# A four-layer graph network on one core: the last two pairs go graph by graph, layer 1's narrow set-up products stand behind the first dense ones, and loads and both ends are ordered anew

**Trace summary.** One profiled execution on the slowest core, in us unless ns is written; L12 is line 12 of the kernel. 1 busy time (PEld: TensorE's weight loads), 2 busy tenths in 40 slices (PEclk: granted clock), 3 DMA queues, 4 the chain that ended last, 5 costly groups with the idle time before them and its releaser, 6 DMA issues.

```text
span 607.6 us, 13118 instructions
## 1 busy us (share of the span) xinstructions
PE 593.6 (98%) x4256; PEld 560.4 (92%) x4256; DVE 519.8 (86%) x1964; ACT 462.5 (76%) x1369; POOL 313.1 (52%) x431
## 2 busy tenths in 40 slices
PE   7999999999999999999999999999999999999986
PEld 6999999999999999999999999999999999998874
DVE  4678999898888989988898898888988988979864
ACT  3567779777887877788788778788778787877855
POOL 4455545645554455555545556454554545544333
PEclk8899999999999999999999999999999999999999
DMA  7311111121012111111111121021112101110011
GB/s 227 111 45 36 28 60 45 62 62 62 29 53 62 45 62 60 63 41 40 62 45 62 62 63 56 24 62 53 53 53 71 59 13 36 44 36 27 29 42 36
DMA packets 24911, 33.10 MB, mean 54 GB/s; under 512 B 2822, under 2 KB 15756, under 8 KB 24844
## 3 DMA queue, kind: packets, MB, share of 16 engines
q1 hardware_dynamic: 24844, 32.27, 17.0%
HBM read 23.87 MB, written 8.39 MB: 53 GB/s over the span
## 4 chain that ended last, share of the span: by engine, by line
PE 89%; DVE 4%; ACT 3%; issue 1%; DMA 1%; POOL 1%; SPq 0%; POOLq 0%; DVEq 0%; ACTq 0%
PE psum L62 54%; PE psum L1514 7%; PE psum L1636 5%; PE psum L1625 5%; PE psum L1740 4%; PE psum L1801 2%; DMA w_setup<-setup_in 1%; PE psum L1689 1%; PE psum L1766 1%; PE psum L1775 1%; PE psum L1654 1%; PE psum L1707 1%; PE psum L1645 1%; PE psum L1730 1%; PE psum L1679 1%
## 5 line engine op out<-in xcount | busy, mean ns | idle before, releaser
L62 PE MATMUL psum<-w_hi,h_hi 128*128 128x258 f32 (+2 forms) x512 | 164.5, 337 | 1.0 <-ACT h_hi L1022 0.4
L62 PE MATMUL psum<-w_lo,h_hi 128*128 128x258 f32 (+2 forms) x512 | 158.9, 326 | 0.0
L62 PE MATMUL psum<-w_hi,h_lo 128*128 128x258 f32 (+2 forms) x512 | 117.1, 343 | 0.0
L62 PEld LDWEIGHTS psum<-w_hi,h_hi 128*128 128x128 f32 x512 | 97.2, 190 | 7.3 <-ACT h_hi L1022 1.8
L62 PEld LDWEIGHTS psum<-w_lo,h_hi 128*128 128x128 f32 x512 | 97.2, 190 | 4.3
L62 PEld LDWEIGHTS psum<-w_hi,h_lo 128*128 128x128 f32 x512 | 78.0, 190 | 3.1
L610 POOL TENSOR_TENSOR y<-y,w_all 128x512 f32<-128x512 f32 (+1 forms) x33 | 41.5, 1257 | 65.9 <-ACT y L1052 65.9
L587 POOL TENSOR_TENSOR rstd<-vareps,minus_half 128x2 f32<-128x2 f32 (+1 forms) x33 | 23.0, 698 | 70.8 <-DVE vareps L2618 70.3
L557 POOL TENSOR_TENSOR rstd<-vareps,minus_half 128x2 f32<-128x2 f32 (+1 forms) x33 | 26.5, 803 | 58.0 <-DVE vareps L2445 57.8
L2542 DVE SCALAR_TENSOR_TENSOR w_setup<-h,attention_rows 128x256 f32<-128x256 f32 x128 | 49.3, 437 | 0.3 <-ACT h L969 0.3
L550 POOL TENSOR_TENSOR xb<-x,value_bias 128x512 f32<-128x512 f32 (+1 forms) x33 | 42.0, 1275 | 12.7 <-DVE x L2422 9.4
(11 more groups left out here) (178 smaller groups left out, 1948.1 us busy)
## 6 DMA issues: line engine op xcount, KB each, us to landing
x<-x_in SPq DMA_DIRECT2D x32, 256.0 KB, 2.8
adjT<-adjT_in SPq DMA_DIRECT2D x64, 128.0 KB, 2.2
y_out<-y SPq DMA_DIRECT2D x31, 256.0 KB, 2.0
adj<-adj_in SPq DMA_DIRECT2D x32, 128.0 KB, 2.7
w_all<-weights_in SPq DMA_DIRECT2D x1, 770.0 KB, 8.6
w_all<-weights_in SPq DMA_DIRECT2D x1, 640.0 KB, 5.1
w_setup<-setup_in SPq DMA_DIRECT2D x1, 517.0 KB, 7.3
w_setup<-setup_in SPq DMA_DIRECT2D x1, 514.0 KB, 4.3
```

The lines of the kernel that those rows point to most:

```text
L62: last = pe.matmul(out, a, b, start=(start and n == 0), stop=(stop and n == len(steps) - 1))
```

**Timings so far.**

- time, median of 3 runs: 608.74 us (607.81 to 611.61)
- profiled execution, its time / its span: 609.39 / 607.6 us
- TensorE (PE) busy: 593.6 us, 98% of the span
- VectorE (DVE) busy: 519.8 us, 86%
- ScalarE (ACT) busy: 462.5 us, 76%
- GpSimd (POOL) busy: 313.1 us, 52%
- DMA: 33.10 MB, mean 54 GB/s
- chain that ended last: PE 89%, DVE 4%, ACT 3%

**Computes.**

```python
h = relu(layernorm(x))
# layer 0: attention with a multiplicative adjacency
q, k, v = h @ Wq.T + bq, h @ Wk.T + bk, h @ Wv.T + bv
w = adj * exp(q @ k.T);            x = x + (w / w.sum(2)) @ v
# layer 1: three hops with an attention transition
Xw = h @ Wv + bv;  sj, si = Xw @ aw[:d], Xw @ aw[d:]
a = adj * exp(leaky(sj_row + si_col + ab));  T = a / (a.sum(-1) + 1e-12)
x = x + relu(h @ Wk0 + bk0 + (T@h) @ Wk1 + bk1 + (T@T@h) @ Wk2 + bk2)
# layer 2: masked attention, softmax over axis 1
Wh = h @ W;  e = leaky(Wh @ a[:256] + (Wh @ a[256:]).T)
x = x + elu(softmax(where(adj > 0.5, e, -9e15), axis=1) @ Wh)
# layer 3: one softmax weight per node
q, k = split(h @ W_qk.T);  v = h @ W_v.T
w = softmax(sum(q @ k.T / 8 * adj, -1), over nodes);  x = x + w * v
```

**Modification.** Pair 30 is taken graph by graph as pair 31 is. At the start the fold of the query and key weights comes ahead of their bias products; the narrow products of layer 1's attention vectors (`do_attention_products`, 12 of them) move from ahead of pair 0's first dense product to behind its scores; loads are reordered accordingly. The loop bodies stay as they are, with two rounds fewer, and the calls of both ends come in another order on every engine. Some waits change their place with the order. The filling products change: two behind the warm-up and one between the first transposes at the start (before: one, behind pair 1's first products); 23 at the end (before: 33).

```diff
-STEADY_FROM, STEADY_TO = 9, 27
+STEADY_FROM, STEADY_TO = 9, 25
-HALVED = (31,)
+HALVED = (30, 31)
...
-        small = psum[:, 2]
-        small1 = psum[:, 3]
-        attention_sums = psum[:, 7].rearrange("p (v d) -> p v d", v=2)
-        warm = psum[:, 0]
+        small = psum[:, 0]
+        small1 = psum[:, 6]
+        attention_sums = psum[:, 2].rearrange("p (v d) -> p v d", v=2)
+        warm = psum[:, 2]
...
@@ the loads' stream, its start
             do_load_x(0)
+            do_load_value_row(0)
             do_load_setup0(0)
+            do_load_w0(0)
             do_load_x(1)
-            do_load_w0(0)
-            do_load_value_row(0)
+            do_load_w1(0)
+            do_load_adj1(0)
+            do_load_adjT0(0)
             do_load_setup1(0)
-            do_load_w1(0)
-            do_load_adjT0(0)
+            do_load_x(2)
+            do_load_w2(0)
             do_load_adjT0(1)
-            do_load_x(2)
...
```

More of the change, by code:

```diff
@@ L492, in _ @@
             do_store(29)
-            do_store(30)
+            do_store(30, half=0)
+            do_store(30, half=1)
             do_store(31, half=0)
@@ L690, in _ @@
                 do_xb(k - 1)
+            do_rstd1(21)
+            do_norm1_1(21)
+            do_norm1_0(21)
+            do_att0(22)
+            do_rstd0(24)
+            do_rstd3(18)
+            do_norm3_0(18)
+            do_norm3_1(18)
+            do_norm0_1(24)
+            do_out(17)
+            do_norm0_0(24)
+            do_xb(24)
+            do_rstd1(22)
+            do_rstd0(25)
+            do_rstd2(20)
+            do_norm0_1(25)
+            do_norm1_1(22)
+            do_norm1_0(22)
+            do_norm0_0(25)
+            do_rstd3(19)
+            do_norm3_1(19)
+            do_norm3_0(19)
+            do_att0(23)
+            do_out(18)
+            do_xb(25)
+            do_rstd2(21)
+            do_rstd0(26)
+            do_norm0_0(26)
             do_rstd1(23)
             do_norm1_0(23)
-            do_rstd0(26)
             do_norm1_1(23)
-            do_norm0_1(26)
             do_rstd3(20)
@@ L706, in _ @@
             do_norm1_1(24)
+            do_att0(25)
             do_rstd3(21)
@@ L812, in _ @@
             do_norm3_1(31)
-            do_out(30)
+            do_out(30, half=0)
+            do_out(30, half=1)
             do_out(31, half=0)
@@ L869, in do_keyq_out @@
                 cols = chosen(half, N)
+                if half is None and p == 0:
+                    act.wait_ge(s_key_vectors, p + 1)
                 act.wait_ge(s_keyq_lo, passed(p, half))
@@ L890, in do_exp0 @@
                 s = p % 2
-                if half is None:
-                    act.wait_ge(s_kbias, passed(p, half))
+                act.wait_ge(s_kbias, passed(p, half))
                 act.wait_ge(s_score0, passed(p, half))
@@ L918, in do_hop2_cols @@
                 g = chosen(half, 1)
-                act.wait_ge(s_hop2_lo, passed(p, half))
+                if half is None and p == 0:
+                    act.wait_ge(s_sij_halved, p + 1)
+                if half != 0:
+                    act.wait_ge(s_hop2_lo, passed(p, half))
                 last = act.activation(hop2_cols[:, s, :, g].rearrange("p v j -> p j v"), hop2[:, g, D:D + 2], ACT.Identity, bias=sij_half[:, 0:1])
@@ L945, in do_trans @@
                 s = p % 2
-                act.wait_ge(s_rowinv1, passed(p, half))
+                if half != 1:
+                    act.wait_ge(s_rowinv1, passed(p, half))
                 for j in graphs(half):
@@ L1205, in _ @@
                 do_negmean1(k - 3)
+            do_hi0(23)
+            do_elu_exp(18)
+            do_kbias(22)
+            do_val0_out(22)
+            do_trans(20)
+            do_exp3(17)
+            do_h0(23)
+            do_transT_up(20)
+            do_exp0(22)
+            do_hi1(21)
+            do_negmean3(18)
+            do_expcol3(17)
+            do_hop1_up(20)
+            do_leaky2(19)
+            do_scaled3(17)
+            do_exp2(19)
+            do_hi3(18)
+            do_keyq_out(23)
@@ new lines, in _ @@
+            do_hop2_cols(21)
+            do_att2(19)
+            do_hop2_up(21)
+            do_mixh_up(19)
+            do_vqk_out(18)
+            do_leaky1(21)
+            do_hi0(24)
+            do_exp1(21)
+            do_elu_exp(19)
+            do_negmean1(22)
+            do_negmean0(25)
+            do_h2(20)
+            do_trans(21)
+            do_kbias(23)
+            do_val0_out(23)
+            do_h0(24)
+            do_transT_up(21)
+            do_exp3(18)
+            do_hi1(22)
@@ new lines, in _ @@
+            do_negmean3(19)
+            do_hop1_up(21)
+            do_exp0(23)
+            do_leaky2(20)
+            do_expcol3(18)
+            do_hi3(19)
+            do_exp2(20)
+            do_hop2_cols(22)
+            do_scaled3(18)
+            do_att2(20)
+            do_leaky1(22)
+            do_exp1(22)
+            do_vqk_out(19)
+            do_mixh_up(20)
+            do_hop2_up(22)
+            do_keyq_out(24)
+            do_elu_exp(20)
+            do_kbias(24)
+            do_negmean0(26)
@@ L1422, in _ @@
-            do_hop2_up(30)
-            do_exp2(28)
-            do_leaky1(30)
-            do_att2(28)
-            do_exp1(30)
+            do_exp0(31, half=0)
+            do_expcol3(26)
+            do_leaky2(28)
+            do_negmean3(27)
+            do_val0_out(31, half=0)
+            do_hop1_up(29)
+            do_exp2(28)
+            do_kbias(31, half=1)
+            do_hi1(30, half=0)
+            do_exp0(31, half=1)
+            do_negmean1(30, half=1)
+            do_att2(28)
+            do_hi3(27)
@@ L1603, in do_val0_hi @@
                 s = p % 2
+                if half is None and p == 0:
+                    pe.wait_ge(s_lower_v0, p + 1)
                 if free is not None:
@@ L1702, in do_hop10_lo @@
                 s = p % 2
-                if half is None and p == 0:
-                    pe.wait_ge(s_hop_bias_lower, p + 1)
                 for j in graphs(half):
@@ L1839, in do_fill7, with do_fill9 @@
             def do_fill7(p):
-                for _ in range(3):
+                for _ in range(2):
                     last = pe.matmul(fill7, dense_r[:, 0:P], dense_r[:, :], start=True, stop=True)
             def do_fill8(p):
+                for _ in range(2):
+                    last = pe.matmul(fill8, dense_r[:, 0:P], dense_r[:, :], start=True, stop=True)
+            def do_fill9(p):
                 for _ in range(1):
-                    last = pe.matmul(fill8, dense_r[:, 0:P], dense_r[:, :], start=True, stop=True)
+                    last = pe.matmul(fill9, dense_r[:, 0:P], dense_r[:, :], start=True, stop=True)
@@ L1847, in _, with do_fill10, do_fill11 @@
+            def do_fill10(p):
+                for _ in range(3):
+                    last = pe.matmul(fill10, dense_r[:, 0:P], dense_r[:, :], start=True, stop=True)
+            def do_fill11(p):
+                for _ in range(1):
+                    last = pe.matmul(fill11, dense_r[:, 0:P], dense_r[:, :], start=True, stop=True)
             do_warm_up(0)
-            do_key_query_biases(0)
+            do_fill0(0)
             do_key_query_weights(0)
             do_turn0_0(0)
+            do_fill1(0)
@@ L2003, in _ @@
                 do_turn0_1(k - 1)
+            do_w3row(17)
+            do_v2_lo(18)
+            do_val0_lo(22)
+            do_hop10_hi(20)
+            do_wh1row(19, free=s_val0_out, count=23)
+            do_score0(22, free=s_elu_pos, count=19)
+            do_transT(20)
+            do_turn1_0(21)
+            do_turn1_1(21)
+            do_hop10_lo(20)
+            do_hop1_t(20)
+            do_keyq_hi(23)
+            do_hop2_hi(21)
+            do_hop0_t(20)
+            do_turn3_0(18)
@@ new lines, in _ @@
+            do_val0_hi(23)
+            do_w3row(18)
+            do_val0_lo(23)
+            do_hop10_lo(21)
+            do_transT(21)
+            do_score0(23)
+            do_turn1_0(22, free=s_val0_out, count=24)
+            do_turn1_1(22)
+            do_wh1row(20)
+            do_hop1_t(21)
+            do_hop2_hi(22)
+            do_keyq_hi(24)
+            do_turn3_0(19, free=s_exp0, count=24)
+            do_turn3_1(19)
+            do_hop2_lo(22)
+            do_hop0_t(21)
+            do_vqk_hi(19)
@@ L2858, in _ @@
                 do_w3(k - 7)
+            do_dots2(19)
+            do_mom1(21)
+            do_lo0(23)
+            do_rowinv1(20)
+            do_elu_pos(18)
+            do_max3(17)
+            do_x3(18)
+            do_stat3(18)
+            do_suminv3(17)
+            do_penalty(19)
+            do_mom0(24)
+            do_aggr3(18)
+            do_transT_rest(20)
+            do_z2(19)
+            do_mom3(18)
+            do_stat0(25)
+            do_soft3(17)
+            do_hop1_rest(20)
@@ new lines, in _ @@
+            do_max2(19)
+            do_lo1(21)
+            do_suminv2(19)
+            do_x2(20)
+            do_lo3(18)
```

(86 more changed lines are left out.)

1864 lines of the change are left out of this document (980 added, 884 removed).

**Forecast.** TensorE was taken to bound the kernel, so only the two ends could change: 608.7 - 1.7 - 3.3 + 0.7 - 2.4 + 0.6 = 602.6 us, with a range from 599.5 to 606.9 us.

**Effect.** The kernel now needs 0.59% less time.

The changed kernel takes 604.92 us (median of 5, 604.58 to 605.07), the kernel before 607.94 us in the same comparison (median of 5, 607.35 to 611.61). The ratio is 0.9941, with a 95% interval from 0.9913 to 0.9969: 3.0 us, or 0.6%, faster. The prediction was 602.6 us with a range from 599.5 to 606.9 us.

A forecast was written before the change was run, and what follows sets the result against it.

The forecast's parts named there:

- TensorE bounds the kernel and only the ends can change: Whole kernel: TensorE is busy 359.75 of 360 us from 120 to 480 us, so only the two ends can gain.
- The wait for the second set-up load goes: Start: TensorE's wait ahead of the narrow attention products disappears as they move behind pair 0's dense products, 1.7 us less.
- new waits on the path from pair 0's scores to its mixing product: Start: less queued work covers this path, so waits there were charged at 0.7 us.
- The clock holds, which gives back 3.3 us: Start, 10 to 20 us: with dense products earlier the granted clock, 0.66 before, no longer falls, 3.3 us less.
- Fillers of the end, 2.4 us less: End: halving pair 30 overlaps its graphs' chains, so fillers fall from 33 to 23 at 0.24 us each, 2.4 us.
- splitting costs about 0.6 us: End: splitting pair 30's vector and scalar work graph by graph adds about 0.6 us.
- The rival, a clock that also falls in the last 20 us: End: fewer fillers drop the clock, costing up to 8 us, start's clock unrecovered, about 614 us; chance of slower 0.03.

**Why the prediction was right in kind and its gain twice the measured one.**

The range held the time and the direction was right. The forecast gain was 6.1 us, the measured one 3.0 us. The two terms that failed erred the same way, by 3.1 us together, so the range held the time by its width and not by its sum. The main cause of the measured gain is the new start. With the new start and the old end the kernel took 606.37 us where the kernel before took 608.39 us (ratio 0.9953, from 0.9931 to 0.9975). With the old start and the new end it took 607.64 us (ratio 0.9977, from 0.9953 to 1.0001). With the changed kernel's narrow attention products put back in front of the first dense product it took 607.45 us, which is 2.5 us more than its 604.92 us.

**TensorE bounds the kernel and only the ends can change: right.** Between the same products of pairs 5 and 20 TensorE needs 263.8 us in both kernels.

**The wait for the second set-up load goes (1.7 us), new waits on the path from pair 0's scores to its mixing product come instead (0.7 us), 1.0 us in all: right in size, by luck in part.** Up to pair 5's hop products the waits fell from 3.06 to 0.96 us, and warm-up and filling products rose from 4.47 to 5.59 us, together 0.98 us less. The charged waits did not come; the three new filling products of the start and a slower warm-up, which the sum left out, took their place. What the move does was named only in part. The narrow products do not just stop waiting for their weights; they now fill the time in which pair 0's scores go through the exponential and the adjacency product. With them in front again, and their weights loaded early enough that nothing waits for them, pair 0's mixing product waited 1.26 us, the clock of the profiled execution stayed at 1.00, and pair 5 came 2.09 us later than in the changed kernel, 0.68 us of it from weights that landed later.

**"The clock holds, which gives back 3.3 us": right for the trace, wrong for the median; this is the first step that failed.** The granted clock was 0.66 from 10 to 20 us before and is 1.00 after, and the same products up to pair 5 take 106.83 us in place of 109.98 us, 3.15 us less. But the profiled execution of the kernel before was one of 609.39 us, and the median of its comparison is 607.94 us. In another comparison 31 executions of it ran from 606.23 to 612.68 us, with mean granted clocks from 0.987 to 0.998; the profiled one had 0.993, the one of median time (608.39 us) 0.995, the quickest 0.998. Taking a thousandth of mean clock as 0.6 us of the span, 0.998 down to 0.993 is 3.0 us, which is the 3.15 us of the trace, and 0.998 down to 0.995 is 1.8 us. This estimate fits the quickest executions: 609.39 less 3.15 is 606.24 us, and 606.23 and 606.17 us are the quickest of two comparisons. The changed kernel's five executions had 0.997 to 0.999 and lie within 0.5 us. So the medians differ by about 1.0 us of waits and fillers, 0.65 us of the end and a remainder of 1.35 us, which I put down to the clock; that last figure is a remainder, not a measurement. The quickest executions of the two kernels bear it out: they differ by 1.65 us (606.23 and 604.58 us), which is the waits and the end without the clock. The mean clock does not explain every execution: two of 611.5 and 611.8 us show 0.998. It leaves out any half rate ahead of the first rise of the clock: with the old start and the new end an execution of 608.18 us ran at half rate up to 13.7 us and has a mean of 0.998.

What the Trainium skill says on this, in "TensorE: Matmul & The Clock Gate", section "What's actually happening", is that the throttled state is the default and that activity releases it. The traces agree for the first products: up to the first rise of the clock the warm-up products start 0.427 us apart in every kernel, where 16 of the same shape took 3.90 us, 0.24 us each, at the end. For the fall they do so in part: the clock fell to 0.50 at 11.6 us, after TensorE had stood idle from 9.3 to 11.0 us, and the dense products rose from some 0.12 to 0.21 us from start to start; but with the narrow products put back in front TensorE stood idle for 1.26 us and no fall followed.

The clock is also not worth its full price by itself. With only the narrow products moved, in the old start, the clock of the profiled execution held at 1.00 and the median time was 609.26 us (ratio 1.0016, from 0.9990 to 1.0042): TensorE met four waits for the other engines, 2.97 us together. The new start pays because the loads and the vector work are reordered with it. What brings the clock down in one execution and not in another stays open. With eight fillers put into the old start's idle time the kernel took 608.58 us (ratio 0.9991), but in its trace the clock had already fallen before them. Both traces with a fall are among those of the old start, and both had their first rise early, at 4.7 us; in the six traces without a fall the clock rose at 6.1 to 7.6 us (five) and at 13.7 us (one, of the old start). So the time of the first rise, in one execution or another, is a rival to the order of calls that no run separates. With the new start and the old end the mean clock was 0.995 in four of ten executions, so the new start does not hold the clock by itself; with both new parts it was 0.997 or more in all ten, five of them with pair 30's key-query product whole.

**"Fillers of the end, 2.4 us less" and "splitting costs about 0.6 us", 1.8 us in all: wrong, this is the second step that failed.** The end gave 0.65 us: from pair 5's hop products to the last product TensorE needed 483.51 us before and 482.86 us after, and 482.82 us with the new end on the old start. Fillers gave 1.65 us (2.4 us forecast) and waits 2.22 us (in the sum at nothing), but the other products took 3.22 us more. I had priced the split in vector and scalar work and not in TensorE's own. Pair 30's key-query product streams the two graphs' columns side by side, so the split turns 12 products of 256 columns into 24 of 128, and a product of 128 columns took as long as one of 256 (275 and 280 ns): 2.66 us in place of 1.50 us. With that product alone taken whole again the kernel took 604.23 us in place of 604.92 us; in the traces the end became 0.47 us shorter, with 1.0 us of products gone and 0.5 us of a new wait. So the split of this product explains 1.2 us of the 3.22 us. The other 2.1 us are spread over many groups and were not tested; the term for the vector and scalar work, 0.6 us, was not measured by itself.

For a weight load of 128 columns the Trainium skill ("TensorE: Matmul & The Clock Gate", section "LDWEIGHTS (loading the stationary operand)") gives the number of columns over 1.2, in ns, 107 ns here. Products of 128 columns followed each other by 0.11 to 0.12 us in the end, which agrees with the load setting the pace; that it does is not shown here, and the rows of the loads themselves read 187 ns each.

**The rival, a clock that also falls in the last 20 us:** it did not come. With 23 fillers in place of 33 the granted clock is 1.00 up to the last product, in the changed kernel's trace.

**What to carry to other kernels.**

A clock that falls in the profiled execution need not fall as far in the median one: hold the profiled execution's own time against the median and the mean clocks of the others before its full price goes into a sum (here 3.15 us in the trace and about 1.35 us in the medians). Work that must be done early but is needed late, such as narrow set-up products, is best placed where the chain is waiting anyway; here that was worth 1.4 us in the trace, while the same move in a start whose other engines could not keep up gave nothing. When a batch is split to shorten a drain, count which products stream both halves side by side: those double in number, and here they did not get cheaper (275 and 280 ns each).

**What the runs showed of the hardware that was not expected.**

The view of the granted clock shows 1.00 for the time ahead of the trace's first change of clock, though TensorE runs at half rate there: in all eight traces the warm-up products start 0.427 us apart, and those of the same shape took 0.24 us each later. The first change, a rise, came between 4.7 and 13.7 us. In the latest case 8 products took 3.77 us from 9.24 us on at a shown 1.00, and 1.98 us in another kernel at the same shown value. The Trainium skill says as much, in "TensorE: Matmul & The Clock Gate", section "Seeing it yourself": these events "have been observed to be unreliable". Durations of known products are the better witness.

The arrival of the first 514 KB of set-up weights moves from execution to execution of nearly the same loads: TensorE first used them at 5.53, 6.30, 6.67 and 6.91 us in the four kernels with the old order of loads. That is 1.4 us, more than the smaller terms of the prediction (0.6 and 0.7 us).

Of 31 executions of one unchanged kernel the times spread over 6.45 us (606.23 to 612.68 us), those of the changed kernel over 0.5 us in 5. Only the length from pair 5's hop products to the last product was steady within 0.2 us in all kernels that share an end, and so could show a gain of 0.65 us that the times hardly could.
